# Top-k routing: search, ranks and slot tokens with fewer VectorE steps, and fillings on TensorE

**Trace summary.** How to read it: one execution, slowest core, us unless ns; L and a number is a source line. 1 busy time by engine, 2 the same in 40 slices (tenths; PEclk the granted TensorE clock), 3 DMA queues, 4 the chain that set the end, 5 groups by cost and what they waited for, 6 DMA issues and landing times.

```text
span 424.6 us, 3489 instructions
## 1 busy us (share of the span) xinstructions
PE 280.7 (66%) x1012; PEld 146.8 (35%) x1012; DVE 326.7 (77%) x518; ACT 169.6 (40%) x261; POOL 276.4 (65%) x170
## 2 busy tenths in 40 slices
PE   7899608697849667888668889783733237998000
PEld 3344203242313222333223327461623114887000
DVE  5979999999999999999999995487466670222146
ACT  1587993333333433534344462645500000543004
POOL 4922896999999993999999922238200006788724
PEclk9999956999897796989897699896655556999755
DMA  7389051365553665235643100001530001474463
GB/s 187 123 230 340 24 183 60 112 186 197 194 173 129 198 216 179 84 116 196 188 178 130 49 0 0 3 0 50 163 92 0 0 0 39 114 176 37 67 168 99
DMA packets 33212, 49.69 MB, mean 117 GB/s; under 512 B 5574, under 2 KB 22700, under 8 KB 33196
## 3 DMA queue, kind: packets, MB, share of 16 engines
q1 hardware_dynamic: 29772, 45.24, 33.5%
q0 software_dynamic: 3424, 4.26, 5.6%
HBM read 43.92 MB, written 5.57 MB: 117 GB/s over the span
## 4 chain that ended last, share of the span: by engine, by line
DVE 29%; POOL 24%; issue 22%; PE 10%; ACT 6%; DMA 4%; POOLq 3%; DVEq 1%; SPq 0%; ACTq 0%
POOL DB L564 9%; DVE PS L1026 8%; POOL ffn_sum_rows L613 5%; POOL DB L541 4%; DVE PS L1036 4%; DVE DB L1029 3%; POOL DB L604 3%; PE PS L1351 2%; DMA ffn_sum_rows<-DB,idx 2%; PE PS L1525 2%; DVE DB L1034 2%; POOLq L582 2%; DVE PS L984 1%; POOL rs L574 1%; DVE BC L1173 1%
## 5 line engine op out<-in xcount | busy, mean ns | idle before, releaser
L1432 PE MATMUL PS<-DB,ident 128*128 128x512 f32 x256 | 135.5, 682 | 50.6 <-POOL DB L541 36.2
L564 POOL TENSOR_TENSOR DB<-DU,BC 128x2048 f32<-128x2048 f32 x31 | 139.7, 4523 | 3.6 <-PE PS L1432 2.9
L1432 PEld LDWEIGHTS PS<-DB,ident 128*128 128x128 f32 x256 | 53.5, 218 | 132.1 <-issue 71.3
L1026 DVE TENSOR_TENSOR_SCAN PS<-PS,DB 128x1024 f32<-128x1024 f32 x32 | 73.0, 2280 | 1.2 <-ACT PS L708 1.1
L708 ACT ACTIVATE PS<-DT,aneg 128x1024 f32<-128x1024 f32 x32 | 35.8, 1118 | 66.0 <-DVE DB L1029 63.5
L717 ACT ACTIVATE PS<-DT,aneg 128x1024 f32<-128x1024 f32 x32 | 35.7, 1117 | 44.3 <-DVE DB L1038 26.0
L541 POOL TENSOR_TENSOR DB<-DB,BC 128x1024 f32<-128x1024 f32 x19 | 44.8, 2360 | 6.9 <-DVE DB L1034 6.9
L604 POOL DMA_INDIRECT DB<-ffn_in_rows,idx x16 | 15.5, 969 | 48.5 <-DVE idx L1260 43.9
L1034 DVE TENSOR_TENSOR_SCAN DB<-PS,DB 128x1024 f32<-128x1024 f32 x19 | 43.3, 2279 | 0.0
L1029 DVE TENSOR_TENSOR DB<-PS,BC 128x1024 f32<-128x1024 f32 x32 | 39.2, 1225 | 1.1
L1036 DVE TENSOR_TENSOR_SCAN PS<-PS,DB 128x1024 f32<-128x1024 f32 x13 | 29.7, 2288 | 0.0
(11 more groups left out here) (205 smaller groups left out, 453.0 us busy)
## 6 DMA issues: line engine op xcount, KB each, us to landing
BC<-bc_rows SPq DMA_DIRECT2D x64, 512.0 KB, 4.7
DA<-in_L_ffn_W_dram SPq DMA_DIRECT2D x16, 256.0 KB, 3.9
DB<-ffn_sum_rows SPq DMA_DIRECT2D x8, 256.0 KB, 3.9
ffn_sum_rows<-zero POOLq DMA_DIRECT2D x4, 384.0 KB, 4.8
X<-in_L_attn_x_dram SPq DMA_DIRECT2D x4, 256.0 KB, 3.9
ffn_in_rows<-DB SPq DMA_DIRECT2D x4, 256.0 KB, 2.4
out_dram<-DB SPq DMA_DIRECT2D x4, 256.0 KB, 2.5
XA<-in_L_attn_conv_w_dram SPq DMA_DIRECT2D x1, 512.0 KB, 4.6
```

The source lines that it names most:

```text
L564: pool.tensor_tensor(DB[:, i, :, :], DU[:, b, :, :], BC[:, i, 0, :].unsqueeze(1).broadcast_to([P, H, T]), ALU.mult).then_inc(s_input_term, 1)
L1026: dve.tensor_tensor_scan(states[0], states[0], DB[:, i, 0, :], 0.0, ALU.mult, ALU.add).then_inc(s_states_first_half, 1)
L1432: last = pe.matmul(PS[:, 2 * hc + h, :], ident[:, :], DB[:, i, h, hc * CH:(hc + 1) * CH], start=(k % NS == 0), stop=False, skip_group_chec ...
```

**Old kernel.**

| what | value |
|---|---|
| median of 3 runs | 426.89 us (426.06 to 427.08) |
| the profiled execution's own time, and its span | 426.34 us, span 424.6 us |
| busy: PE, DVE, ACT, POOL | 280.7, 326.7, 169.6, 276.4 us |
| chain that ended last, by engine | DVE 29%, POOL 24%, issue 22%, PE 10% |
| the routing (search to indices) | from 309.4 to 351.7 us of the span |
| granted TensorE clock from 309 to 350 us | 0.50 (of 2.4 GHz) |
| L857, ACT copy of 128x256 f32 out of PSUM | 372 ns each |

**Computes.**

```python
N = B * S                                  # 2048 tokens
k = int(CAPACITY_FACTOR * N / E)           # 256 for each of E = 8 experts
xf = x.reshape(N, D)
route_prob = jax.nn.softmax(xf @ Ws + bs, axis=-1).T
route_vals, routes = jax.lax.top_k(route_prob, k)
xin = xf[routes]
h = jax.nn.gelu(jnp.einsum('ekd,edf->ekf', xin, W1) + b1[:, None, :])
out = jnp.einsum('ekf,efd->ekd', h, W2) + b2[:, None, :]
out = out * route_vals[..., None]
final = jnp.zeros((N, D), dtype=x.dtype).at[routes.reshape(-1)].add(out.reshape(-1, D))
```

**Patch.**

- The scan reads the counts in PSUM and the copy to SBUF is gone. The matrix of earlier partitions holds -1 where it held 0 and 0 where it held 1, so one addition to the scan gives the rank; the subtraction and the reduction for `need` go.
- The one-hots compare the integer slot parts directly; the conversions to bf16 are gone.
- The two payloads of the slot table, p and 128 t, are added by TensorE into the same 128 columns, by two products per tile. ScalarE makes the second payload (VectorE before), and VectorE's steps behind it handle half the columns.
- Fillings: 14 ahead of the search, 3 behind each round, 24 behind the rank products.

```diff
--- before.py
+++ after.py
@@ -100,11 +100,13 @@
         diagd = sb("diagd", [P, H, P])
         expn = sb("expn", [P, NT])
         ones_b = sb("ones_b", [P, P], BF16)
-        earlier = sb("earlier_token", [P, P], BF16)
+        not_earlier = sb("minus_not_earlier_token", [P, P], BF16)
+        zeros_b = sb("zeros_b", [P, P], BF16)
         iota_p = sb("iota_p", [P, 1], I32)
         iota_pf = sb("iota_pf", [P, 1])
         iota_n = sb("iota_n", [P, 2 * LO], I32)
         iota_b = sb("iota_b", [P, 2 * LO], BF16)
+        iota_away = sb("iota_less_away", [P, LO], BF16)
         grp = sb("grp", [P, 3], I32)
         grpf = sb("grpf", [P, 3])
         of_expert = sb("of_expert", [P, E])
@@ -193,23 +195,19 @@
         level = sb("level_with_high", [P, NT, E], I16)
         ge = sb("ge", [P, 2, E, NT], BF16)
         sel = sb("sel", [P, E, NT], BF16)
-        tot = sb("tot", [P, 2, E, NT])
         run = sb("run", [P, 2, E, NT])
         need = sb("need", [P, E])
         rank = sb("rank", [P, 2, E, NT])
         slot = sb("slot", [P, E, NT], I32)
         shi = sb("slot_high_i", [P, E, NT], I32)
         slo = sb("slot_low_i", [P, E, NT], I32)
-        hib = sb("slot_high", [P, E, NT], BF16)
-        lob = sb("slot_low", [P, E, NT], BF16)
 
         BCb = BCf.bitcast(BF16)
         ohh = lent(BCb, 0, NT, E, HI)
         ohl = lent(BCb, NT * E * HI, NT, E, LO)
         ohv = lent(BCb, NT * E * (HI + LO), NT, 2, E, LO)
         reach = lent(BCb, 2 * 3 * ALL, NT, NTHR, E)
-        dm = sb("dm", [P, 2, E, LO])
-        dv = sb("dv", [P, 2, LO])
+        dm = sb("dm", [P, E, LO])
         tok = sb("tok", [P, LO])
         spread = sb("spread", [P, LOW_HI, LO])
         idx = sb("idx", [P, E, SH], I32)
@@ -338,6 +336,8 @@
         s_dt_u_second = sem("dt_u_second")
         s_first_input_half = sem("first_input_half")
         s_z_taken = sem("z_taken")
+        s_low_one_hots = sem("low_one_hots")
+        s_tile_one_hots = sem("tile_one_hots")
         s_y_first_chunk = sem("y_first_chunk")
         s_log_argument = sem("log_argument")
         s_tap_weights = sem("tap_weights")
@@ -493,11 +493,12 @@
             pool.memset(xnT[1][:, 0:HALO], 0.0)
             pool.memset(ident[:, :], 0.0)
             pool.memset(ones_b[:, :], 1.0)
+            pool.memset(zeros_b[:, :], 0.0)
             pool.memset(fresh[:, :, :, :], 1.0)
             pool.drain().then_inc(s_constants, 1)
             pool.affine_select(out=ident[:, :], in_=ident[:, :], compare_op=ALU.not_equal, fill=1.0, base=0,
                                pattern=[[-1, P]], channel_multiplier=1).then_inc(s_identity_made, 1)
-            pool.affine_select(out=earlier[:, :], in_=ones_b[:, :], compare_op=ALU.is_ge, fill=0.0, base=-1,
+            pool.affine_select(out=not_earlier[:, :], in_=zeros_b[:, :], compare_op=ALU.is_ge, fill=-1.0, base=-1,
                                pattern=[[1, P]], channel_multiplier=-1)
             pool.memset(fresh[:, :, :, 0:1], 0.0)
             pool.iota(iota_p[:, :], pattern=[[1, 1]], base=0, channel_multiplier=1)
@@ -852,6 +853,13 @@
             act.wait_ge(s_logits_less_max, 1)
             act.activation(LG[:, :, :], LG[:, :, :], ACT.Exp).then_inc(s_exp_logits, 1)
 
+            for half in range(2):
+                act.wait_ge(s_low_one_hots, half + 1)
+                for t in range(half * NT // 2, (half + 1) * NT // 2):
+                    last = act.activation(ohv[:, t, 1, :, :].rearrange("p e l -> p (e l)"),
+                                          ohl[:, t, :, :].rearrange("p e l -> p (e l)"), ACT.Copy, scale=float(t * P))
+                last.then_inc(s_tile_one_hots, 1)
+
             def take_turned(e):
                 act.wait_ge(s_gathered_turned, e + 1)
                 act.copy(xiT[e % 2][:, :], PS[:, 2 + e % 2, 0:KSEL]).then_inc(s_gathered_t, 1)
@@ -990,6 +998,7 @@
             maximum(1)
             dve.wait_ge(s_constants, 2)
             dve.tensor_copy(iota_b[:, :], iota_n[:, :])
+            dve.tensor_scalar(iota_away[:, :], iota_n[:, 0:LO], -float(AWAY), None, ALU.add)
             dve.tensor_copy(iota_pf[:, :], iota_p[:, :])
             for col, shift, mask in ((0, 4, 127), (1, 0, LOW_HI - 1), (2, 3, 127)):
                 dve.tensor_scalar(grp[:, col:col + 1], iota_p[:, :], shift, mask, ALU.logical_shift_right, ALU.bitwise_and)
@@ -1198,16 +1207,11 @@
             dve.wait_ge(s_rows_summed, 1)
             by_kind = lambda a: a.rearrange("p (k e t) -> p k e t", k=2, e=E)
             row = lambda a: a.rearrange("p k e t -> p (k e t)")
-            dve.tensor_copy(row(tot[:, :, :, :]), PS[:, 6, 0:2 * P])
-            dve.drain()
-            dve.tensor_tensor_scan(row(run[:, :, :, :]), row(fresh[:, :, :, :]), row(tot[:, :, :, :]), 0.0,
+            dve.tensor_tensor_scan(row(run[:, :, :, :]), row(fresh[:, :, :, :]), PS[:, 6, 0:2 * P], 0.0,
                                    ALU.mult, ALU.add)
-            dve.tensor_reduce(need[:, :], tot[:, 0, :, :], AX_X, ALU.add)
-            dve.drain()
-            dve.tensor_tensor(rank[:, :, :, :], run[:, :, :, :], tot[:, :, :, :], ALU.subtract)
-            dve.tensor_scalar(need[:, :], need[:, :], -1.0, float(KSEL), ALU.mult, ALU.add)
-            dve.drain()
-            dve.tensor_tensor(rank[:, :, :, :], rank[:, :, :, :], by_kind(PS[:, 6, 2 * P:4 * P]), ALU.add)
+            dve.drain()
+            dve.tensor_scalar(need[:, :].unsqueeze(2), run[:, 0, :, NT - 1:NT], -1.0, float(KSEL), ALU.mult, ALU.add)
+            dve.tensor_tensor(rank[:, :, :, :], run[:, :, :, :], by_kind(PS[:, 6, 2 * P:4 * P]), ALU.add)
             dve.drain()
 
             need_b = need[:, :].unsqueeze(2).broadcast_to([P, E, NT])
@@ -1225,34 +1229,26 @@
             dve.tensor_scalar(shi[:, :, :], slot[:, :, :], 4, None, ALU.arith_shift_right)
             dve.tensor_scalar(slo[:, :, :], slot[:, :, :], LO - 1, None, ALU.bitwise_and)
             dve.drain()
-            dve.tensor_scalar(hib[:, :, :], shi[:, :, :], float(AWAY), None, ALU.add)
-            dve.tensor_copy(lob[:, :, :], slo[:, :, :])
-            dve.drain()
-
 
             for half in range(2):
                 ts = slice(half * NT // 2, (half + 1) * NT // 2)
-                for dst, part in ((ohl, lob), (ohh, hib)):
-                    dve.tensor_tensor(dst[:, ts, :, :],
-                                      iota_b[:, 0:LO].unsqueeze(1).unsqueeze(1).broadcast_to([P, NT // 2, E, LO]),
-                                      part[:, :, ts].rearrange("p e t -> p t e").unsqueeze(3).broadcast_to([P, NT // 2, E, LO]),
-                                      ALU.is_equal)
+                for dst, part, count in ((ohl, slo, iota_b), (ohh, shi, iota_away)):
+                    last = dve.tensor_tensor(dst[:, ts, :, :],
+                                             count[:, 0:LO].unsqueeze(1).unsqueeze(1).broadcast_to([P, NT // 2, E, LO]),
+                                             part[:, :, ts].rearrange("p e t -> p t e").unsqueeze(3).broadcast_to([P, NT // 2, E, LO]),
+                                             ALU.is_equal)
+                    if dst is ohl:
+                        last.then_inc(s_low_one_hots, 1)
                 dve.drain()
                 low = ohl[:, ts, :, :].rearrange("p t e l -> p t (e l)")
-                dve.tensor_scalar(ohv[:, ts, 0, :, :].rearrange("p t e l -> p t (e l)"), low, iota_pf[:, :], None, ALU.mult)
-                for t in range(half * NT // 2, (half + 1) * NT // 2):
-                    last = dve.tensor_scalar(ohv[:, t, 1, :, :].rearrange("p e l -> p (e l)"),
-                                             ohl[:, t, :, :].rearrange("p e l -> p (e l)"), float(t), None, ALU.mult)
-                last.then_inc(s_one_hots, 1)
+                dve.tensor_scalar(ohv[:, ts, 0, :, :].rearrange("p t e l -> p t (e l)"), low, iota_pf[:, :], None, ALU.mult
+                                  ).then_inc(s_one_hots, 1)
 
             dve.wait_ge(s_slot_tokens, 1)
-            dve.tensor_tensor(dm[:, :, :, :].rearrange("p v e l -> p v e l"),
-                              PS[:, 4, 0:2 * E * LO].rearrange("p (v e l) -> p v e l", v=2, e=E),
-                              of_expert[:, :].unsqueeze(1).unsqueeze(3).broadcast_to([P, 2, E, LO]), ALU.mult)
-            dve.drain()
-            dve.tensor_reduce(dv[:, :, :], dm[:, :, :, :].rearrange("p v e l -> p v l e"), AX_X, ALU.add)
-            dve.drain()
-            dve.scalar_tensor_tensor(tok[:, :], dv[:, 1, :], float(P), dv[:, 0, :], ALU.mult, ALU.add)
+            dve.tensor_tensor(dm[:, :, :], PS[:, 4, 0:E * LO].rearrange("p (e l) -> p e l", e=E),
+                              of_expert[:, :].unsqueeze(2).broadcast_to([P, E, LO]), ALU.mult)
+            dve.drain()
+            dve.tensor_reduce(tok[:, :], dm[:, :, :].rearrange("p e l -> p l e"), AX_X, ALU.add)
             dve.drain()
             dve.tensor_tensor(spread[:, :, :], tok[:, :].unsqueeze(1).broadcast_to([P, LOW_HI, LO]),
```

(25 more changed lines are left out.)

**Predicted.** Bound by one serial chain from the logits to the first gather, VectorE and TensorE handing work to each other: 1.9 + 1.1 + 0.4 + 1.4 + 0.8 + 0.8 = 6.4 us faster, about 420.5 us, range 418.5 to 423.2.

**After the run.** Faster: a run takes 1.2% less time than it did.

| | before | after |
|---|---|---|
| median | 426.97 us (426.06 to 427.08, 4 runs) | 422.14 us (421.53 to 422.97, 4 runs) |
| ratio, 95% interval | | 0.9879 (0.9855 to 0.9904) |
| profiled execution, its span | 426.34 us, 424.6 us | 422.07 us, 420.2 us |

The kernel became 4.8 us faster; the forecast was 6.4 us (420.5 us), with 422.14 us inside its range.

A forecast was written before the change was run, and what follows sets the result against it.

The forecast's parts named there:

- The search gains some 2.2 us of 3 and loses 0.3 us in the first round: Ten search rounds: fillings hold the clock, counts end some 0.3 us earlier per round; 2.2 less 0.3, 1.9 us gained.
- Ranks without the copy, the subtraction and the reduction 1.1 us, conversions to bf16 0.4 us: Rank stage: copy, subtraction and reduction leave the chain, about 1.1 us; conversions go, 0.4 us; compares unchanged with integers.
- The products for the second payload, 128 t, on ScalarE: 1.4 us: One-hots: twice 0.83 us of VectorE products move to ScalarE, eight estimated at 2.0 us there; 1.4 us gained of 1.6.
- Slot products at the upper clock: 0.8 us: Last slot products: eight took 1.90 us; the same columns in sixteen warm ones should save 0.8 us.
- Half the columns in the steps behind the slot products: 0.6 us: Behind the slot products: the 0.58 us reduction and its neighbours halve, 0.6 us gained.
- The index product 0.2 us shorter: Index product behind the slot table: running warm, it gains 0.2 us.
- The strongest case for the other side: Clock never rises: fourteen fillings delay the search 1.7 us, rounds might lose 0.2 us each; about 429.5 us; slower 0.02.

The follow-up runs named there:

- a second comparison: The changed kernel run once more with nothing edited, beside the kernel before on another chip: 421.66 us, ratio 0.9867 (0.984 to 0.9893).

**Why the prediction came out as it did.**

The forecast was 6.4 us faster, all of it in the stretch between the last logit product and the gather indices, passed on to the end. The measured change was 4.8 us (426.97 to 422.14 us), and 5.3 us in a second comparison (427.0 to 421.66 us). By the intervals of the ratios the gain is 4.1 to 6.2 us in the first (0.9855 to 0.9904) and 4.6 to 6.8 us in the second (0.984 to 0.9893), so 6.4 us lies just above the first and inside the second.

The main cause: that stretch is a serial chain of VectorE and TensorE, and it went from 45.8 us to 39.6 us in one profile of the changed kernel and 40.4 us in another, while the 73 us from the indices to the end stayed as they were (73.1, 73.0 and 73.5 us). Of this, 3.8 us are work taken off VectorE: with the change but without any of the added products of ones, whose results nobody reads, the stretch was 42.0 us. The other 1.6 to 2.4 us are TensorE's clock, which those products raised from 0.5 to 1.0 for most of the stretch; put alone into the kernel before, they shortened it by 1.7 us, to 44.1 us.

Step by step:

- **The search gains some 2.2 us of 3 and loses 0.3 us in the first round.** Right in mechanism, too high. A round went from 2.22 to 1.97 us, 0.25 us and not 0.3. In the first profile two of the nine intervals between the rounds' counts were longer, 2.15 and 2.22 us: the clock had fallen, and the three products of ones, 1.28 us long on the chain, stood ahead of the counts. The first counts came 0.4 us late, and 0.8 us in the second profile, where no round was slow. Net gain up to the end of the search: 1.4 us, where 1.9 us was forecast; 1.4 us in the second profile too.
- **Ranks without the copy, the subtraction and the reduction 1.1 us, conversions to bf16 0.4 us.** Right, and slightly low: the ranks gained 1.2 us and the conversions 0.4 us. The scan takes 0.69 us from PSUM as it took from SBUF, and a comparison of 1,024 columns 1.22 us with an integer operand as with bf16. The two rank products were 0.2 us shorter by the clock, which the sum had left out. The Trainium skill, page "VectorE: DVE Perf Modes", section "Rules for kernel authors", says of elementwise work on a matmul's output to accept the PSUM rate or to copy first if many operations follow. The trace agrees with its first half: with only the scan left to read the copied columns, the copy's 0.42 us bought nothing.
- **The products for the second payload, 128 t, on ScalarE: 1.4 us.** Right: 7.45 us to 5.94 us from the first one-hots to the last slot products, 1.5 us. ScalarE's eight took 1.71 us, not the estimated 2.0 us. With this part alone undone the same stage was 7.44 us again.
- **Slot products at the upper clock: 0.8 us.** A matter of the execution. In the first profile of the changed kernel the last sixteen took 1.07 us against 1.90 us, in the second 1.88 us, since there the clock fell just ahead of them. TensorE's waits were the same in both: 1.47 us from the last product of ones to the first slot products and 1.78 us between their two halves. When the payload's products went back to VectorE the first wait was 2.16 us and the last slot products took 1.90 us, and with the products of ones alone in the kernel before it was 3.78 us and they took 1.90 us as well. ScalarE's part shortens that wait; that this keeps the clock up more often is suggested and not shown.
- **Half the columns in the steps behind the slot products: 0.6 us.** Right, 2.39 to 1.79 us.
- **The index product 0.2 us shorter.** Wrong: it took 0.62 us in every profile. The clock was at 0.5 there in each, in the first profile of the changed kernel 6.5 us after the last product of ones and 1.2 us after the last slot product. What it takes at the upper clock no run shows.

Added up, the forecast of 6.4 us for the stretch stands against 6.2 us in one profile and 5.4 us in the other. That the first comes so close is in part luck: 0.5 us too much for the search and 0.2 us for the index product stand against 0.5 us too little, of which the rank products' 0.2 us were in no term. The step that failed was to take the clock for held from the end of the search to the indices: it falls at a place that differs between executions, so the terms that rest on it, 0.8 us for the slot products and 0.2 us for the index product, are to be counted in part or not at all.

The first pair of profiles showed 1.9 us more ahead of the changed stretch. A kernel with only the two added constants took 428.53 us beside 428.17 us (ratio 1.0007, 0.9986 to 1.0028), so they don't cost 1.9 us; up to 1.2 us lies within the interval. Over eight profiles the last logits ended at 305.7 to 307.6 us. The five of kernels with the change had a mean of 306.9 us; the two with exactly the code of before up to there stood at 305.7 and 307.6 us, as far apart as the 1.9 us in question. The profile of before was the luckiest one: its load landed at 5.25 us, in the seven others at 5.56 to 6.06 us, and its four products at about 51 us were done (2.00 us, as in two others) before the clock fell (3.22 us in the first profile of the changed kernel). With ranges of 1.0 to 3.7 us within one kernel's runs, the medians of 4.8 and 5.3 us and the 5.4 to 6.2 us of the stretch don't contradict each other. How the clock's fall is distributed over executions, and so the exact mean gain, stays open.

The Trainium skill, page "TensorE: Matmul & The Clock Gate", Part 1, says that the number of matmuls at the lower clock differs between runs of the same kernel. The trace agrees in kind: the same fourteen products of ones, issued at the same place behind the logits, took 4.55, 5.14, 5.29 and 5.70 us on the chain in four executions.

The strongest case for the other side, that the clock never rises and the products of ones only delay the work, did not occur: the clock was up from the third round on at the latest in every profile with them. Its grain of truth is the fall in the middle of the search, which made about one round slow in three of the five.

**What to carry to other kernels.**

Work taken off a serial chain is forecast well from the durations of the rows; what rests on a clock that must be held through a wait is worth a part of its price: the last slot products were fast in two of three profiles with a wait of 1.47 us ahead of the first ones, and in neither of the two with 2.16 and 3.78 us. Products of ones that fill the idle time inside a loop raised the clock by themselves within two rounds, so an extra block ahead of the loop bought nothing here (39.4 us without, 39.6 and 40.4 us with). Before a difference between two profiles in code that hardly changed is explained, look at how much that stretch moves between profiles of the same code: here 1.9 us.

**What the runs showed of the hardware that was not expected.**

- The clock fell in the middle of the search although TensorE had 0.68 us of counts and 0.81 us of products of ones in a round of 1.97 us; it did so in three of five profiles with such products behind each round (325.5 us in the first), for about one round, and came back. In all three it fell in the second round behind the one long idle time of the search, 1.65 us; the two profiles without a fall had that idle time too.
- Three products of 512 columns whose results nobody reads took 1.28 us on the chain at the lower clock and stood ahead of the next counts; at the upper clock they took 0.81 us, within TensorE's idle time, and delayed nothing. They cost most just when the clock is down.
- ScalarE takes 1.71 us for eight scaled copies of 128 bf16 columns, 0.21 us each in a row, although each lasts 0.295 us by the page of the profile.
